# Output projection ahead of the first feed-forward products, and a small silu behind the last exponential

**Profiler page.** How to read it: one execution, slowest core, us unless ns; L and a number is a source line. 1 busy time by engine, 2 the same in 40 slices (tenths; PEclk the granted TensorE clock), 3 DMA queues, 4 the chain that set the end, 5 groups by cost and what they waited for, 6 DMA issues and landing times.

```text
span 283.8 us, 4679 instructions; the slowest of 8 cores (280.2 to 283.8 us)
## 1 busy us (share of the span) xinstructions
PE 240.0 (85%) x1687; PEld 174.8 (62%) x1687; DVE 210.9 (74%) x506; ACT 140.6 (50%) x261; POOL 107.1 (38%) x106
## 2 busy tenths in 40 slices
PE   1598998899896887247969999999979989899993
PEld 0252343333443663036658879898979989789992
DVE  7587879999985899999999865674972454658554
ACT  1625777888874546434356562645422323262320
POOL 4802453000011003588989994987560000100000
PEclk9999999999997999958999999999996999999999
DMA  4999900000000000000000000000000000000000
GB/s 90 235 158 272 296 5 1 4 1 3 3 0 0 5 0 0 0 1 2 0 0 2 1 2 0 0 2 0 2 0 2 1 0 2 0 1 18 2 0 22
DMA packets 9703, 8.06 MB, mean 28 GB/s; under 512 B 3472, under 2 KB 8528, under 8 KB 9680
## 3 DMA queue, kind: packets, MB, share of 16 engines
q1 hardware_dynamic: 9680, 7.76, 10.9%
HBM read 7.46 MB, written 0.26 MB: 27 GB/s over the span
## 4 chain that ended last, share of the span: by engine, by line
PE 59%; DVE 21%; POOL 7%; ACT 5%; issue 4%; DMA 2%; SPq 1%; ACTq 0%; DVEq 0%; POOLq 0%
PE bank L1051 51%; PE bank L1294 3%; POOL left L531 3%; DVE fsum L923 2%; DVE xn L786 2%; ACT right L614 2%; DMA left<-in_L_wmod 2%; DVE right L753 2%; DVE NM L822 2%; POOL left L535 1%; PE bank L1347 1%; DVE fmin L916 1%; DVE fmax L917 1%; DVE right L741 1%; POOL left L522 1%
## 5 line engine op out<-in xcount | busy, mean ns | idle before, releaser
L1051 PE MATMUL bank<-right 128*32 128x256 f32 (+3 forms) x496 | 52.7, 356 | 6.0 <-DVE NM L822 2.2
L822 DVE TENSOR_REDUCE NM<-bank 128x1 f32<-128x512 f32 x64 | 40.5, 682 | 6.8 <-PE bank L1051 6.8
L1051 PEld LDWEIGHTS bank<-right,left 128*128 128x128 f32 x320 | 39.0, 199 | 6.1 <-DVE left L930 3.6
L1051 PEld LDWEIGHTS bank<-right 128*32 128x32 f32 (+2 forms) x496 | 20.0, 102 | 35.1 <-DVE NM L822 9.9
L1051 PE MATMUL bank<-right,left 128*128 128x65 f32 x320 | 39.7, 281 | 1.9 <-DVE left L930 1.9
L614 ACT ACTIVATE right<-bank 128x512 f32<-128x512 f32 x64 | 34.6, 593 | 7.7 <-PE bank L1051 7.5
L531 POOL TENSOR_TENSOR left<-left,frec 128x1024 f32<-128x1024 f32 x16 | 30.5, 1908 | 4.4 <-DVE frec L924 4.3
L1051 PE MATMUL bank<-right,w 128*128 128x256 f32 x128 | 30.6, 382 | 0.3 <-DVE right L1017 0.3
L658 ACT ACTIVATE left<-left 128x1024 f32<-128x1024 f32 x16 | 16.9, 1058 | 24.9 <-POOL left L524 24.9
L1017 DVE TENSOR_TENSOR right<-right,bank 128x256 f32<-128x256 f32 x32 | 13.3, 420 | 18.0 <-ACT right L703 17.9
L703 ACT ACTIVATE right<-bank 128x256 f32<-128x256 f32 x32 | 12.2, 384 | 27.0 <-PE bank L1051 22.2
(11 more groups left out here) (210 smaller groups left out, 413.8 us busy)
## 6 DMA issues: line engine op xcount, KB each, us to landing
w<-in_L_ffn_W SPq DMA_DIRECT2D x2, 1024.0 KB, 12.9
left<-in_L_wmod SPq DMA_DIRECT2D x2, 384.0 KB, 7.8
left<-in_L_attn_Wq SPq DMA_DIRECT2D x1, 512.0 KB, 6.3
left<-in_L_attn_Wk SPq DMA_DIRECT2D x1, 512.0 KB, 7.5
wv<-in_L_attn_Wv SPq DMA_DIRECT2D x1, 512.0 KB, 7.3
wo<-in_L_attn_Wo SPq DMA_DIRECT2D x1, 512.0 KB, 10.0
right<-NMT SPq DMA_DIRECT2D x32, 1.0 KB
xin<-in_L_attn_x SPq DMA_DIRECT2D x1, 256.0 KB, 3.3
```

The source lines that it names most:

```text
L822: nc.vector.tensor_reduce(NM[:, i, h:h + 1], bank[u % 3][:, :], AX.X, ALU.max, negate=True).then_inc(S["s1_red"], 1)
L1051: return nc.tensor.matmul(o, l, r, start=start, stop=stop)
```

**Old kernel.**

| | before |
|---|---|
| median of 3 runs | 285.74 us (285.69 to 285.95) |
| profiled execution, its own time | 285.54 us |
| its span, slowest core | 283.8 us |
| spans of the 8 cores | 280.2 to 283.8 us |
| TensorE busy | 240.0 us, 85% of the span |
| VectorE busy | 210.9 us, 74% |
| ScalarE busy | 140.6 us, 50% |
| GpSimd busy | 107.1 us, 38% |

**Reference program.**

```python
# layer 0 (per batch element x: 512 x 128)
h = _layernorm(x) * (1 + ca) + sa
x = x + ga * _L0_attn_ref(h, ...)          # 16 heads of 8, low-rank projections
h = _layernorm(x) * (1 + cb) + sb
x = x + gb * _L0_ffn_ref(h, ...)

def _L0_attn_ref(x, W_qkv_v, W_qkv_u, W_o_v, W_o_u):
    ...
    attn = softmax(q @ k.T * scale)
    y = attn @ v
    return y @ W_o_v.T @ W_o_u.T           # the output projection ("out0")

def _L0_ffn_ref(x, w_gate, w_up, w_down):
    gate = fp4_linear(x, w_gate)           # fp4_linear quantizes both operands in blocks of 16
    y = fp4_linear(x, w_up)                # ("gate_up")
    h = silu(gate) * y                     # ("hidden")
    return fp4_linear(h, w_down)           # ("down")
# layer 1: modulated linear attention with exponential feature maps, then 8 experts with top 2
```

**Change tried.** Two edits. In `feed_forward_order`, `out0` 1 is issued right behind `out0_turn` 1, ahead of `gate_up` 0; before, it stood between `gate_up` 0 and `gate_up` 1. In `attention0_order`, a new item `warm_silu` stands behind all exponentials and ahead of `turn_x` 0: a silu over one column on ScalarE whose result nobody reads. The table for Silu is loaded there instead of at the first `gate_up`.

```diff
@@ attention0_order
     while done[0] < pairs + 10:
         second(1)
-    return order + [("turn_x", 0)]
+    return order + [("warm_silu", 0), ("turn_x", 0)]
@@ feed_forward_order
-    items = "out0_turn gate_up out0 gate_up out0_add norm_f hidden hidden scale_f".split() + ["prep"] * len(PREP)
+    items = "out0_turn out0 gate_up gate_up out0_add norm_f hidden hidden scale_f".split() + ["prep"] * len(PREP)
@@ ScalarE
+            def warm_silu(k):
+
+                nc.scalar.activation(warm[:, :], cT[:, 0:1], ACT.Silu)
+
```

More of the change, by code:

```diff
@@ L706, in _ @@
                 silu_c=silu_c, turn_wu=turn_wu, fold_qkv=fold_qkv, modulate_q=modulate_q, qkv=qkv, setup=setup, v0=v0, prep=prep,
-                maxima_turn=maxima_turn, warm_exp=warm_exp, s2=s2, pv_out=pv_out, out0_turn=out0_turn, turn_x=turn_x, gate_up=gate_up, turn_h=turn_h,
+                maxima_turn=maxima_turn, warm_exp=warm_exp, warm_silu=warm_silu, s2=s2, pv_out=pv_out, out0_turn=out0_turn, turn_x=turn_x, gate_up=gate_up, turn_h=turn_h,
                 turn_a=turn_a, f_raw=f_raw, f_exp=f_exp, value=value, turn_q=turn_q, turn_k=turn_k, project_turn=project_turn,
```

**Effect.** Run time went up by 0.67%.

| | before | after |
|---|---|---|
| median | 285.74 us (3 runs, 285.69 to 285.95; with two more beside the kernel after, 284.45 to 291.84) | 287.55 us (5 runs, 287.07 to 314.58) |
| ratio of the times | | 1.0067, 95% interval 1.0035 to 1.0099 |
| profiled execution, its own time | 285.54 us | 287.55 us |
| its span, slowest core | 283.8 us (core 7) | 285.3 us (core 0) |
| spans of the 8 cores | 280.2 to 283.8 us | 280.4 to 285.3 us |

The change made the kernel slower by 0.67%. One of the five executions on each side (291.84 us before; 314.58 us after, with a lowered TensorE clock on half of its cores) is left out of the ratio; the other four took 284.45 to 285.95 us before and 287.07 to 287.69 us after.

A forecast was written before the change was run, and what follows sets the result against it. It took a relay of TensorE, ScalarE and VectorE as the bound; 0.36 us (table load) and about 0.4 us (order) delay gate_up 1 by 0.76 us, likeliest sum 0.8 us, giving 286.5 us, range 285.3 to 287.6 us.

The forecast's parts named there:

- the deviation: GpSimd's reciprocal deviation, one of scale_f's two inputs: to come about 0.8 us sooner, as the residual add needs no gate_up; buys nothing.
- the second gate and up product: gate_up 1 on TensorE, now behind everything: to end 0.76 us later, with silu, hidden product and scale_f following.
- the sum: Likeliest total delay from table load, order and clock: 0.8 us, nearly all handed on to the end.
- the table load's delay: On ScalarE, load and small silu hold the copy of 89.57 until about 89.93, 0.36 us later; out0_turn waits for it.
- the silu behind the load: At the load's old place on ScalarE: this silu waited for TensorE anyway, so the 1.28 us load sat in idle time.
- The order's part: out0 directly behind out0_turn: TensorE stands idle while ScalarE copies the turned Y, about 0.4 us.
- The clock: TensorE at half clock around gate_up: the gap may prolong the low clock, by up to 0.83 us more.
- The way to the other side: Shift moves a later low-clock TensorE stretch into idle time: gives back about 1.6 us, 0.8 us net, ending at 284.9 us.

**Why the prediction was right in direction and wrong in size.**

**Direction and mechanism.** It said that the change brings forward something nobody waits for (the deviation, by way of the residual add), and pushes back what VectorE waits for, the second gate and up product. The second half is what happened: on a core with the same clock before and after, the scaling of the second half's tokens, with all behind it, started at 95.37 instead of 94.18 us, behind the second hidden product. The first half was wrong in its number, though nothing hung on it. The deviation was to come about 0.8 us sooner. With the new order alone it came 0.45 us sooner (ready at 93.69 instead of 94.14), and with the table load as well 0.18 us later (94.32), which was still 1.05 us ahead of its use.

**The main cause.** The second gate and up product, and with it the scaling, comes 1.19 us later, 0.66 us by the table load on ScalarE and the rest by the new order, and every level of the core spans rises by about as much: core 2 had a span of 282.5 us before and 283.7 us after. A kernel with the order of before and only a delay of that size on ScalarE took 287.37 us, 0.66% above before, as the whole change does (287.55 us, 0.67%, and 287.11 us, 0.58%, when run again). The delay costs the kernel more than its own 1.2 us, for its time is that of the slowest of eight cores. The span of the slowest core is 283.4 us in the mean of 50 executions before and 285.1 us in 16 executions after, 1.7 us more. The highest level itself rose by about 1.25 us (283.94 to 285.19 us); the rest comes from more executions that have a core on it, 15 of 16 against 31 of 50.

**The step that failed: the sizes in the sum, the table load's delay first.** The sum had 0.36 us for the table load, 0.4 us for the order and almost nothing for the clock; the runs showed 0.66 us, 0.55 us and, in the mean span of the slowest core, about 0.5 us (1.7 us less the 1.2 us). Of the forecast 0.76 us, 0.36 us were the time by which the table load and the small silu hold back ScalarE's copy of the turned first half. It measured 0.66 us: the copy of the turned first half started at 89.94 instead of 89.28 us. The 0.36 came from the slowest core, where that copy started only at 89.57, because TensorE, in front of it, was at half clock; on cores at full clock it was ready 0.3 us sooner and so lost more. (Between the slowest cores of the two profiles the copy moved by 0.38 us, from 89.57 to 89.95, for this reason.) With the small silu alone, the scaling started 0.65 to 0.75 us later; with an Exp in its place, which loads no table, the copy stayed at 89.28 us. The prediction also said that the silu behind the load waited for TensorE in any case. That holds for the slowest core alone: on a core at full clock this silu started at 91.93 us, right behind the load, 0.5 us after its product was done. Still, moving the load gave nothing back, as nothing on the chain waited for this first silu. The Trainium skill ("ScalarE: Activation LUTs", section "What ACT_TABLE_LOAD costs") puts a switch of table at 1283 ns for the load and about 1380 ns for a drain, 2.66 us together. The load agrees (1.28 us in every trace here); the drain shows in none: the small silu began 0.02 us after the load ended (88.54 + 1.28 = 89.82, then 89.84).

**The order's part.** With the output projection ahead of the first gate and up product, TensorE was to stand idle for one copy, 0.4 us. The order alone moved the scaling by 0.55 us. TensorE's idle time was 0.46 us, but the way from the turn of Y to the end of the second gate and up product grew by 0.72 us: before, the first product started 0.25 us after the turn had started, under its tail; now the projection starts 0.87 us after it and takes 0.10 us more. Some 0.17 us of that met slack behind the product: before, the second silu was done at 93.52 us, while VectorE was still busy with the first hidden product. Together the two parts are 0.66 + 0.55 = 1.21 us where 0.76 us were forecast.

**The clock.** "The gap may prolong the low clock, by up to 0.83 us" stood in the prediction, but the likeliest sum had next to nothing for it (0.76 us from the two other terms, 0.8 us in all). This term failed too. On a core that had half clock there, the stretch cost 1.32 us before and 1.62 us after, so 0.30 us on top of the 1.19. This makes 1.5 us from one slowest profiled core to the other (283.8 to 285.3 us of span). The stretch also became more frequent with the new order: 12 of 32 profiled cores had it in the four profiles with that order and no filled gaps, 2 of 24 in the three with the order of before. With TensorE's new gaps filled by idle transposes, none of 8 had it. The order alone, with the 0.46 us gap only, had it on 3 of 8 cores, the small silu alone, with the other gap only (1.21 us), on none of 8; so the gap behind the turn of Y is the likelier cause, which one profile of each doesn't prove. Filling the gaps did not save the kernel, which still took 286.99 us, since cores also reach the highest level by lost clock early and late in the kernel. The Trainium skill ("TensorE: Matmul & The Clock Gate", section "HAM oscillation — how this bites in real kernels") describes such a pattern: TensorE waits between bursts of matmuls, there for DMA, and begins the next burst at the low clock. The filled gaps agree with that for this stretch; no run here shows it for the late one, which came on core 2 and not on core 1 after the same idle time.

**The way to the other side.** It was that a shift moves a late half-clock stretch out of the way and gives back about 1.6 us. A late stretch measured 3.2 us of a core's span. A shift does change how often it comes: 189 of 400 cores were on or above its level before, 62 of 264 with a delay of 0.5 to 0.7 us (the order alone, the small silu alone, and the whole with an Exp). Their kernels took 285.05 to 285.65 us against 285.77 us, with 9 of these 264 cores on the highest level where before had 51 of 400: the delay was made up for, but none of the three ratios is clear of 1. With the whole change and its 1.2 us, 46 of 128 cores were at or above the late level, fewer than before, but 32 of these stood on the highest one. So there is something in this way, but with the whole change it did not help.

**What stays open.** Why a delay of 0.5 to 0.7 us puts fewer cores on the top level, and one of 1.2 us more. That the larger share on top needs only the delay and not the order is shown, by the delay alone (17 of 56 cores). What decides on the late stretch was not tried. Cores 1 and 2 after did the same work in the same time up to 212 us, but their clocks had differed before: around 116 to 130 us, where both have a half-clock stretch, it began on core 1 about 2 us sooner (0.50 granted from 118 to 120 us, against 0.97 on core 2).

**What to carry to other kernels.**

A table load put "in idle time" is free only if it ends before the next instruction of that engine is ready; here 1.28 us went into a gap of 0.75 us (88.53 to 89.28), and the place where it stood before held back only a silu that nothing on the chain waited for. Before work is moved ahead of other work on an in-order engine, look at which of the two the next engine waits for last, and at what ran under the tail of the instruction that now gets a direct dependant. On a kernel of eight cores, read terms of a sum from a core in the usual state of the clock as well as from the slowest, and compare levels of core spans, not medians alone: a delay of 0.55 us showed in every level of core spans and not in the kernel's time.

**What was not expected of the hardware.**

The core spans of one kernel fall on a few sharp levels, and a delay in one stage moves them rigidly: 279.3, 282.5 and 283.8 us before; 280.4, 283.7 and 285.2 us with 1.2 us of delay, in the whole change and, to 0.1 us, in the kernel with the order of before and the delay alone. Levels differ by TensorE's half-clock stretches, and the late one alone costs 3.2 us of 283. Two cores of one execution that had run the same work to 0.01 us from 206 to 212 us differed in whether they got it (granted 1.00 and 0.51 from 212 to 214 us, cores 1 and 2 of the kernel after).
